# Graph attention: another way to find the softmax shift, guard the totals and add the mixed values into X

**Profiler page.** One profiled execution on the slowest core, in us unless ns is written; L12 is line 12 of the kernel. 1 busy time (PEld: TensorE's weight loads), 2 busy tenths in 40 slices (PEclk: granted clock), 3 DMA queues, 4 the chain that ended last, 5 costly groups with the idle time before them and its releaser, 6 DMA issues. The chain is left out here.

```text
span 2843.4 us, 65334 instructions
## 1 busy us (share of the span) xinstructions
PE 2270.0 (80%) x23024; PEld 1654.9 (58%) x23024; DVE 1909.2 (67%) x3175; ACT 1442.2 (51%) x2723; POOL 1875.6 (66%) x1278
## 2 busy tenths in 40 slices
PE   2677777764974888888888887979977999999998
PEld 2466766662442555555555556434546777777777
DVE  6899999994345888888888886101125665666665
ACT  0398998893025888888888884000004222222221
POOL 2287878832407777777777771666765887777772
PEclk7599999997985999999999998999997999999999
DMA  6357667667802111111111223995973222222223
GB/s 62 112 153 201 184 191 201 184 193 193 206 27 72 50 49 48 48 52 50 48 48 48 55 38 87 213 212 116 206 146 60 60 55 51 57 52 55 52 50 49
DMA packets 254084, 286.53 MB, mean 101 GB/s; under 512 B 174884, under 2 KB 192621, under 8 KB 250686
## 3 DMA queue, kind: packets, MB, share of 16 engines
q1 hardware_dynamic: 205475, 249.62, 36.8%
q0 software_dynamic: 48464, 34.99, 6.5%
HBM read 171.47 MB, written 113.34 MB: 100 GB/s over the span
## 5 line engine op out<-in xcount | busy, mean ns | idle before, releaser
L399 POOL DMA_INDIRECT scratch_slots<-sort_pay,sort_slot x440 | 639.0, 1452 | 203.4 <-issue 202.5
L1926 POOL TENSOR_TENSOR score<-score,rise 125x1000 f32<-125x1000 f32 x261 | 558.9, 2160 | 223.8 <-DVE peaks L1862 182.9
L2301 POOL DMA_INDIRECT gathered_rows<-scratch_projected,src_i x385 | 472.9, 1228 | 165.7 <-issue 101.5
L1862 DVE CUSTOM_DVE_ANT_0 score<-raw,log_in 125x1000 f32<-125x1000 f32 (+1 forms) x348 | 330.1, 967 | 117.8 <-PE raw L1732 46.7
L1799 ACT ACTIVATE rise<-raw 125x1000 f32<-125x1000 f32 (+1 forms) x350 | 312.4, 918 | 118.1 <-PE raw L1732 70.3
L1752 PE MATMUL probsT<-ident,score 125*125 125x125 f32 x2175 | 340.6, 284 | 35.4 <-ACT score L1809 14.8
L1752 PEld LDWEIGHTS probsT<-ident,score 125*125 125x125 f32 x2175 | 281.0, 190 | 111.2 <-DVE weighed L1880 66.1
L885 PE MATMUL built<-pair_weight,hot 125*128 125x125 bf16 x3750 | 246.0, 227 | 68.9 <-DVE pair_weight L830 68.1
L885 PEld LDWEIGHTS built<-pair_weight,hot 125*128 125x128 bf16 x3750 | 225.7, 102 | 82.0 <-DVE pair_weight L830 80.8
L830 DVE TENSOR_TENSOR pair_weight<-hot,w_parts 125x3456 bf16<-125x3456 bf16 x125 | 246.0, 1968 | 17.2
L1880 DVE COPY weighed<-probsT 125x500 f32<-125x500 f32 x400 | 249.5, 670 | 11.3 <-PE probsT L1752 11.3
(11 more groups left out here) (311 smaller groups left out, 4456.6 us busy)
## 6 DMA issues: line engine op xcount, KB each, us to landing
weights_in<-scratch_weightsT SPq DMA_DIRECT2D x50, 1093.8 KB
scratch_weightsT<-wT SPq DMA_DIRECT2D x25, 1367.2 KB
scratch_logs<-log SPq DMA_DIRECT2D x75, 437.5 KB
log_in<-scratch_logs SPq DMA_DIRECT2D x75, 437.5 KB
counts_in<-scratch_counts SPq DMA_DIRECT2D x25, 683.6 KB
scratch_counts<-cc SPq DMA_DIRECT2D x24, 683.6 KB
scratch_slots<-sort_pay,sort_slot POOLq DMA_INDIRECT x440
weights_in<-scratch_weightsT SPq DMA_DIRECT2D x50, 127.0 KB
```

Source lines behind the costliest of these rows:

```text
L399: nc.gpsimd.indirect_dma_start(rows, bass.IndirectOffsetOnAxis(ap=slot[:, c:c + 1], axis=0), pay[:, c, :], None).then_inc(sort["placed"][u ...
L1862: nc.vector.tensor_tensor_reduce(out=halves(score[u][h]), in0=seen, in1=halves(log_in[:]), scale=1.0, scalar=FLOOR, op0=ALU.add, op1=ALU.m ...
L1926: nc.gpsimd.tensor_tensor(score[u][h][:, here], score[u][h][:, here], rise[:, b, PIECE * (1 - k):PIECE * (2 - k)], ALU.add).then_inc(added, 1)
L2301: nc.gpsimd.indirect_dma_start(gathered[:, g % GATHERS, k, :], None, projected, bass.IndirectOffsetOnAxis(ap=src_i[:, FIRST + g, k:k + 1], ...
```

**Timings so far.**

| | before |
|---|---|
| time, median of 3 runs | 2853.11 us (2853.07 to 2858.99) |
| profiled execution, own time / span | 2845.18 us / 2843.4 us |
| busy: TensorE, VectorE, ScalarE, GpSimd | 2270.0, 1909.2, 1442.2, 1875.6 us |
| 1000 to 1650 us (attention): TensorE, VectorE, ScalarE, GpSimd busy of 650 us | 533.1, 552.7, 534.6, 514.2 us |
| exponentials, first to last start | 895.2 to 1724.9 us |

**Reference program.**

```python
def _gat_forward(h, src, dst, Wq, Wk, Wv):
    q, k, v = (einsum('ni,hio->hno', h, W) for W in (Wq, Wk, Wv))
    e = leaky_relu(einsum('hed,hed->he', q[:, src], k[:, dst]), negative_slope=0.2)
    seg_max = vmap(lambda x: segment_max(x, dst, num_segments=n))(e)
    ex = exp(e - seg_max[:, dst])
    denom = vmap(lambda x: segment_sum(x, dst, num_segments=n))(ex)
    alpha = ex / maximum(denom, 1e-09)[:, dst]
    out = vmap(lambda m: segment_sum(m, dst, num_segments=n))(alpha[..., None] * v[:, src])
    return out.transpose(1, 0, 2).reshape(n, 4 * 32)
...
x = x + _L1_gnn_ref(h, src, dst, Wq, Wk, Wv)
```

**Change tried.** The shift of a row and head is minus the larger of its peak and five times its peak. Before, VectorE found it in three operations (maximum over the pieces, steepening, sum). Now ScalarE writes five times the peaks beside the peaks, and one negated maximum on VectorE runs over both; that maximum comes behind VectorE's move of group 6. The guard of the totals against zero goes from a VectorE operation to a ScalarE operation that adds the tiny value. The mixed values are no longer scaled into a buffer and then added to X: four operations, one for each head, read them from PSUM, multiply and add in one.

```diff
-        peaks = [P, 2, HEADS, len(PIECES)];  top, steep, zeros = [P, HEADS];  mixed_rows = [P, D]
+        peaks = [P, 2, HEADS, 2, len(PIECES)];  tiny = [P, 1]
...
 # ScalarE
+            def steepen(t, u):
+                act.wait_ge(summed, t * SUMS + SUMS)
+                nc.scalar.activation(peaks[:, u, :, 1, :], peaks[:, u, :, 0, :], ACT.Copy, scale=1.0 / SLOPE).then_inc(steepened, 1)
+
+            def keep_positive(t, u):
+                act.wait_ge(exped, t * HEADS + HEADS)
+                nc.scalar.activation(total[:, u, :], total[:, u, :], ACT.Relu, bias=tiny[:]).then_inc(totalled, 1)
...
                     if has(t):
                         raise_group(t, u, g)
+                        if g == LAST:
+                            steepen(t, u)
...
                         exp_head(t - 1, 1 - u, g)
+                    if g == HEADS and has(t - 1):
+                        keep_positive(t - 1, 1 - u)
                     for a in mine[1:]:
                         move_probs(of, of_u, a)
...
 # VectorE
             def find_shift(t, u):
-                dve.wait_ge(summed, t * SUMS + SUMS)
-                nc.vector.tensor_reduce(top[:], peaks[:, u], axis=AX.X, op=ALU.max).then_inc(steps, 1)
-                dve.wait_ge(steps, t * 2 + 2)
-                nc.vector.scalar_tensor_tensor(steep[:], top[:], 1.0 / SLOPE - 1.0, zeros[:], ALU.mult, ALU.max).then_inc(steps, 1)
-                dve.wait_ge(steps, t * 2 + 3)
+                dve.wait_ge(steepened, t + 1)
                 if not (known(t) and t < 2):
                     dve.wait_ge(exped, t * HEADS - HEADS)
-                nc.vector.scalar_tensor_tensor(shift[:, u, :], top[:], -1.0, steep[:], ALU.mult,
-                                               ALU.subtract).then_inc(shifted, 1)
+                nc.vector.tensor_reduce(shift[:, u, :], peaks[:, u].rearrange("p h s n -> p h (s n)"), axis=AX.X, op=ALU.max,
+                                        negate=True).then_inc(shifted, 1)
...
             def finish(t, u):
-                nc.vector.scalar_tensor_tensor(share[:], total[:, u, :], TINY, total[:, u, :], ALU.max, ALU.max).then_inc(norm_steps, 1)
-                dve.wait_ge(norm_steps, t * 3 + 1)
-                nc.vector.reciprocal(share[:], share[:]).then_inc(norm_steps, 1)
-                dve.wait_ge(norm_steps, t * 3 + 2)
+                dve.wait_ge(totalled, t + 1)
+                nc.vector.reciprocal(share[:], total[:, u, :]).then_inc(norm_steps, 1)
+                dve.wait_ge(norm_steps, t + 1)
                 dve.wait_ge(mix_turned, t + 2)
-                nc.vector.tensor_tensor(mixed_rows[:].rearrange("p (h o) -> p h o", h=HEADS),
-                                        mixed.rearrange("p (h o) -> p h o", h=HEADS),
-                                        share[:].unsqueeze(2).broadcast_to([P, HEADS, HID]), ALU.mult).then_inc(norm_steps, 1)
-                dve.wait_ge(norm_steps, t * 3 + 3)
                 own = row_of(X, t) if not known(t) else X[:, t, :]
-                nc.vector.scalar_tensor_tensor(own, mixed_rows[:], 1.0, own, ALU.mult, ALU.add).then_inc(finished, 1)
+                for h in range(HEADS):
+                    head = slice(h * HID, (h + 1) * HID)
+                    ins = nc.vector.scalar_tensor_tensor(own[:, head], mixed[:, head], share[:, h:h + 1], own[:, head], ALU.mult, ALU.add)
+                ins.then_inc(finished, 1)
...
                         add_logs(t, u, g)
-                        if g == GROUPS - 1:
-                            find_shift(t, u)
                     for a in now:
                         if a not in BY_ACT:
                             move_probs(of, of_u, a)
+                    if g == LAST and has(t):
+                        find_shift(t, u)
```

More of the change, by code:

```diff
@@ L1603, in attention @@
         weighed = e(nc.sbuf_tensor(unique("weighed"), [P, RING, HEADS, P], F32))
[L1604 to L1607, removed]
+        peaks = e(nc.sbuf_tensor(unique("peaks"), [P, 2, HEADS, 2, len(PIECES)], F32))
+        tiny = e(nc.sbuf_tensor(unique("tiny"), [P, 1], F32))
         shift = e(nc.sbuf_tensor(unique("shift"), [P, 2, HEADS], F32))
@@ L1611, in attention @@
         mixed_copy = e(nc.sbuf_tensor(unique("mixed_copy"), [D, P], F32))
-        mixed_rows = e(nc.sbuf_tensor(unique("mixed_rows"), [P, D], F32))
         raw = e(nc.psum_tensor(unique("raw"), [P, HEADS, 512], F32))
@@ L1626, in attention @@
         shifted = sem("shifted")
-        steps = sem("shift_steps")
+        steepened = sem("peaks_steepened")
+        tiny_made = sem("tiny_made")
+        totalled = sem("totals_kept_positive")
         exped = sem("exped")
@@ L1834, in tile @@
                         exp_head(t - 1, 1 - u, g)
+                    if g == HEADS and has(t - 1):
+                        keep_positive(t - 1, 1 - u)
                     for a in mine[1:]:
                         move_probs(of, of_u, a)
+            act.wait_ge(tiny_made, 1)
             all_tiles(act, tile)
@@ L1862, in add_logs @@
                     nc.vector.tensor_tensor_reduce(out=halves(score[u][h]), in0=seen, in1=halves(log_in[:]), scale=1.0, scalar=FLOOR,
-                                                   op0=ALU.add, op1=ALU.max, accum_out=peaks[:, u, h, p:p + 1]).then_inc(summed, 1)
+                                                   op0=ALU.add, op1=ALU.max, accum_out=peaks[:, u, h, 0, p:p + 1]).then_inc(summed, 1)
             def find_shift(t, u):
-                dve.wait_ge(summed, t * SUMS + SUMS)
-                nc.vector.tensor_reduce(top[:], peaks[:, u], axis=AX.X, op=ALU.max).then_inc(steps, 1)
-                dve.wait_ge(steps, t * 2 + 2)
-                nc.vector.scalar_tensor_tensor(steep[:], top[:], 1.0 / SLOPE - 1.0, zeros[:], ALU.mult, ALU.max).then_inc(steps, 1)
-                dve.wait_ge(steps, t * 2 + 3)
+                dve.wait_ge(steepened, t + 1)
                 if not (known(t) and t < 2):
                     dve.wait_ge(exped, t * HEADS - HEADS)
-                nc.vector.scalar_tensor_tensor(shift[:, u, :], top[:], -1.0, steep[:], ALU.mult,
-                                               ALU.subtract).then_inc(shifted, 1)
+                nc.vector.tensor_reduce(shift[:, u, :], peaks[:, u].rearrange("p h s n -> p h (s n)"), axis=AX.X, op=ALU.max,
+                                        negate=True).then_inc(shifted, 1)
             def move_probs(t, u, a):
@@ L1907, in tile @@
                             move_probs(of, of_u, a)
-            nc.vector.memset(zeros[:], 0.0).then_inc(steps, 1)
+                    if g == LAST and has(t):
+                        find_shift(t, u)
+            nc.vector.memset(tiny[:], TINY).then_inc(tiny_made, 1)
             dve.sem_inc(finished, 1)
```

**Estimate beforehand.** It took attention, 25 tiles of about 34 us, to be bound by delays in a ring of TensorE, VectorE, ScalarE and GpSimd, no engine full. 0.45 + 0.15 - 0.1 = 0.5 us a tile, 12.5 us, gave 2840.6 us, range 2828 to 2850.

**Outcome.** Change in run time: +0.44%.

The changed kernel is slower: 2865.80 us (median of 14 runs, 2862.03 to 2882.89) against 2855.69 us (14 runs, 2845.64 to 2876.96), a ratio of 1.0044 with a 95% interval of 1.0023 to 1.0064. The ratio isn't the quotient of the two medians, which is 1.0035; the difference of the medians is 10.1 us. The profiled execution of the changed kernel took 2851.91 us, with a span of 2850.1 us.

A forecast was written before the change was run, and what follows sets the result against it.

The forecast's parts named there:

- VectorE's addition into X waited for GpSimd, and operations that read PSUM do not: Attention: the 1.15 us addition with both tensors in SBUF waits for GpSimd; four new PSUM-reading ones take 0.5 us together.
- 0.45 us gained a tile in `finish`: End of the totals: VectorE, free by 1328.8 instead of about 1329.8, starts group five's scores with ScalarE, gaining 0.45 us.
- 0.15 us gained by the shift: Turn to the next tile: VectorE, freed earlier from the shift, reaches the next scores some 0.15 us sooner.
- 0.1 us charged for ScalarE's two operations: ScalarE gets two operations of about 0.2 us, the guard mostly inside its 0.22 us wait before the move; cost 0.1 us.
- The sum, 25 tiles at 0.5 us: Attention stage: 0.45 + 0.15 - 0.1 = 0.5 us saved a tile, 12.5 us over 25 tiles.
- The strongest way to slower: ScalarE's additions delay group five's scores 0.3 us a tile, VectorE's gain lost in TensorE waits; about 2861 us; slower 0.07.

**Why the prediction was wrong.**

The forecast was 2840 us, 12.5 us saved, with a chance of 0.07 for slower; measured were 10 us lost. **The main cause is TensorE's granted clock.** The change makes an undisturbed tile of attention 0.48 us shorter, 34.30 to 33.82 us. In every tile TensorE is idle for 1.24 us while it waits for the exponentials, and with the shorter tile the clock falls there from 2.4 to 1.2 GHz in every fourth tile, which makes that tile and the next 4.7 us longer together. Over the stage, by the time from the first exponential to the last, in one profiled execution of each kernel:

| | kernel before | changed kernel | difference |
|---|---|---|---|
| TensorE's idle gap filled with eight transposes a tile, no falls | 828.1 us | 816.1 us | -12.0 us |
| lost to falls of the clock | 1.6 us | 24.7 us | +23.1 us |
| as it is | 829.7 us | 840.8 us | +11.1 us |

Counted tile by tile, against tiles without a fall, the losses are 2.4 and 24.8 us; the first tile, which differs from one execution to another, makes the rest. That the last line is so near the 10 us between the medians is in part luck: the whole executions that it was read from differ by 6.7 us, and the length of attention varies among executions. The sign doesn't hang on it. Three traces with the short tile (the changed kernel on two chips, and the one with only the new guard and additions) have attention at 840.7 to 844.1 us; three with the old tile length (the kernel before, the one with only the new shift, and the changed one with a delay) have 829.7 to 835.6 us. Of these, falls take 24.6 to 28.0 us with the short tile and 1.6 to 7.5 us with the old one.

- *VectorE's addition into X waited for GpSimd, and operations that read PSUM do not.* Right. The old addition ended 0.15 us after the GpSimd addition beside it whenever it ran long (1.15 us or more) and took 0.29 us with GpSimd's just ended or GpSimd idle. The four additions together took 0.73 us beside GpSimd's work, against an estimate of 0.5 us, and ended at 1329.09, 0.09 us before the scores: in time, but barely.
- *0.45 us gained a tile in `finish`, as VectorE then starts on group five with ScalarE.* Right as a mechanism: with the new guard and additions alone an undisturbed tile took 33.8 us, so the whole gain is from there. The size is luck. In the tile that the forecast read it is 0.30 us (34.12 to 33.82), for VectorE still began 0.12 us after ScalarE; in every second tile the old addition took 1.52 us instead of 1.15 and the gain is 0.66 us. The mean is 0.48 us.
- *0.15 us gained by the shift.* Wrong. VectorE idled 2.63 us after the change and still began 0.42 us after the scores, as before. With the shift alone the tiles stayed at 34.1 and 34.5 us and the ratio was 0.9998.
- *0.1 us charged for ScalarE's two operations.* They took 0.31 and 0.21 us and cost nothing that shows: the undisturbed tile is 33.8 us with the guard's alone and with both.
- *The sum, 25 tiles at 0.5 us, is what the kernel's time changes by.* This is the step that failed. The sum was right for undisturbed tiles, 12.0 us, its errors cancelling; but it put a change of the clock at nothing, without a reason: the forecast does not speak of the clock. Before, the granted clock was 0.99 in attention (940 to 1700 us); that was no constant of the kernel, and after the change it was 0.95, which cost 23.1 us more than before.
- *The strongest way to slower, ScalarE's two operations delay its move before TensorE turns the mixed values, 2861 us.* It ended near the measured time for a reason that did not occur: no move was late, and the undisturbed tile got shorter.

That the falls, and no direct cost of the new operations, took the gain is shown from two sides. Eight useless transposes a tile in the gap in which the clock falls removed every fall in the tiles after the first and made the changed kernel faster than the kernel before (ratio 0.9943, interval 0.9918 to 0.9969). And the changed kernel with a delay that brings back the old tile length had attention 6.3 us shorter than the changed kernel beside it (834.4 against 840.7 us) and the time of before (ratio 1.0008). Every operation of the change is present in both.

Less sure is what in the tile brings the falls. Its length is the simplest reading, but not the only one: the three kernels with the old length also leave TensorE idle longer at another place, behind the additions into X. One such place in the kernel before, then the same place in the changed one:

```profile
1332.54 0.37 PE L1752 MATMUL probsT<-ident,H 125*125 125x125 f32 x1 [0.65 <-ACT weighed L1815]
```

```profile
1332.20 0.37 PE L1751 MATMUL probsT<-ident,H 125*125 125x125 f32 x1 [0.34 <-ACT weighed L1822]
```

In every second tile of the kernel before it is 1.00 us. So TensorE is idle more in the kernels that have few falls, and yet it is the shorter tile that suffers; but no run changed the tile's length and left this second gap alone, so the two aren't told apart.

The Trainium skill, on the page "TensorE: Matmul & The Clock Gate", Part 1, says that the lower clock is the default and activity releases it; the traces agree, in that the clock was at 1.2 GHz only from the idle gap on, and full throughout once the gap was filled. It also says that the chip's watch on activity runs freely and is not started anew by a kernel. That would explain why the falls hang on how the tile's length carries the gap along, and why executions of one kernel differ. No run here shows the watch itself; what is shown is that falls come more often with the short tile (9 to 11 in attention, most groups beginning with one of 10.2 us or more) than with the old one (3 to 6, nearly all of 3.4 us), with the same operations, and not by which rule.

**What to carry to other kernels.**

Where TensorE's work has idle gaps in every turn of a loop, the clock granted in the profile need not be a constant: with a turn 1.4% shorter it went from 0.99 to 0.95 here, and that cost twice what the change saved. So when a saving on another engine doesn't arrive, read length and granted clock turn by turn, and compare turns at full clock with the others. If the shorter turn brings falls, a little harmless TensorE work in the gap can keep what was saved, as eight transposes a turn did here.

**What the runs showed of the hardware that was not expected.**

- The clock fell at a gap of only 1.24 us in TensorE's work, the third in a row after 1.39 and 1.07 us. The same three gaps passed without a fall in most tiles, and with the third one filled there was no fall in any tile after the first.
- The falls are regular: every 139.9 to 140.0 us in the first trace of the changed kernel, which is four of its tiles with the loss in them. In all traces the falls from the second tile to the twenty-fourth came 16.6 to 18.1 us after the tile's first exponential (the two kernels with the gap filled had none). The gap lies 16.2 to 17.4 us after it, so the clock fell in the gap or up to 0.7 us behind it.
- In the groups of falls of the short tile the half clock lasted 10.2 us, and 3.4 us more from the gap of the next tile, or 13.7 us at one go.
- An idle VectorE began 0.42 us after the scores that it waited for at the turn of a tile, and ScalarE 0.15 us after the same scores. VectorE had been idle for 2.63 us, so it was not its earlier work; what it was isn't settled.
- A VectorE addition of 125x128 with both inputs in SBUF took 1.15 or 1.52 us beside a GpSimd addition and ended 0.15 us after it; with GpSimd's just ended, or GpSimd idle, it took 0.29 us. For a guard of 125x4 it was 1.47 against 0.15 us. Four operations of 125x32 that read PSUM took 0.73 us together beside the same GpSimd work.
